# Routed rows turned by transfers inside SBUF instead of on TensorE, the second product two tiles behind, expert weights in seven pieces

## What was changed

The turn leaves TensorE. After the product of tile t, SyncE issues a transposing transfer from `rh` to `ht` inside SBUF (`turn_h`, line 551 of the changed kernel), which raises `d_ht`; `rh` and `ht` become rings of HR = 3. `ht_turn` on TensorE and `ht_out` on VectorE are gone. TensorE's loop becomes: first product of t, second product of t - 2. The copies and the store of the output move with it. The gathered rows get GR = 5 buffers and GD = 4 tiles of lead. An expert's weights come in seven transfers, four for the first product and three for the second; from the second expert on GpSimd waits for each before it issues the next. The last stage's weights come one transfer every second tile from tile 12 on, their split moves to tiles 30 to 35, and the small steps that make the last stage's addresses to tiles 38 to 47.

```diff
-GR = 7
-GD = 6
+GR = 5
+GD = 4
+HR = 3
...
+            def turn_h(t):
+                if t == 0:
+                    eng.wait_ge(s.c_pad, HR)
+                eng.wait_ge(s.v_rh, 2 * (t + 1))
+                if t >= HR:
+                    eng.wait_ge(s.p_dn, t - HR + 1)
+                eng.dma_start(m.ht[t % HR][:], m.rh[t % HR][:], transpose=True).then_inc(s.d_ht[t % HR], 16)
+
             for t in range(ET):
                 if t + GD < ET:
                     load_g(t + GD)
-                if t == 3:
+                turn_h(t)
+                if t == 12:
                     for k in range(3):
                         eng.wait_ge(s.d_h[k], stored(NB * ITEMS - 3 + k))
-                    for c in range(HC):
-                        eng.dma_start(m.wd_raw[:, c], sw2[c]).then_inc(s.d_wd, 16)
+                if 12 <= t < 12 + 2 * HC and t % 2 == 0:
+                    eng.dma_start(m.wd_raw[:, (t - 12) // 2], sw2[(t - 12) // 2]).then_inc(s.d_wd, 16)
...
             def load_up(k, e):
                 buf = (k + 2) % EBUF
-                for cs in (slice(0, DC // 2), slice(DC // 2, DC)):
+                for n in range(DC // 2):
+                    cs = slice(2 * n, 2 * n + 2)
                     eng.dma_start(m.w_up[buf][:, cs, :],
...
+                    if k >= 1:
+                        eng.wait_ge(s.d_wup[buf], 16 * (DC // 2 * (k // EBUF) + n + 1))
...
-            def ht_out(t):
...
             def routed_product(t):
-                if t >= 2:
-                    eng.wait_ge(s.p_ht, t - 1)
+                if t >= HR:
+                    eng.wait_ge(s.d_ht[t % HR], nth(t - HR, HR))
...
             def routed_down(t, place, down_loaded):
                 eng.wait_ge(s.g_w, down_loaded)
-                eng.wait_ge(s.v_ht, t + 1)
+                eng.wait_ge(s.d_ht[t % HR], nth(t, HR))
...
-            def ht_turn(t):
...
             for t in range(ET):
                 place, up_loaded, down_loaded = plan_of(t)
                 routed_up(t, place, up_loaded)
-                if t >= 1:
-                    routed_down(t - 1, *before)
-                ht_turn(t)
-                before = place, down_loaded
-            routed_down(ET - 1, *before)
+                if t >= 2:
+                    routed_down(t - 2, *before[0])
+                before = (before + [(place, down_loaded)])[-2:]
+            routed_down(ET - 2, *before[0])
+            routed_down(ET - 1, *before[1])
```

More of the change, by code:

```diff
@@ L104, in __init__ @@
         self.p_ru, self.a_sil, self.v_rh = one("p_ru"), one("a_sil"), one("v_rh")
-        self.p_ht, self.v_ht, self.p_dn, self.a_y, self.v_y, self.d_y = (
-            one("p_ht"), one("v_ht"), one("p_dn"), one("a_y"), one("v_y"), ring("d_y", 2))
+        self.d_ht, self.p_dn, self.a_y, self.v_y, self.d_y = (
+            ring("d_ht", HR), one("p_dn"), one("a_y"), one("v_y"), ring("d_y", 2))
         self.c_pad, self.g_turn = one("c_pad"), one("g_turn")
@@ L252, in __init__ @@
         self.gt = [rt(f"gt{p}", [P, DC, P], BF16) for p in range(GR)]
-        self.rh = [rt(f"rh{p}", [P, HC * P], BF16) for p in (0, 1)]
-        self.ht = [rt(f"ht{p}", [P, HC, P], BF16) for p in (0, 1)]
+        self.rh = [rt(f"rh{p}", [P, HC * P], BF16) for p in range(HR)]
+        self.ht = [rt(f"ht{p}", [P, HC, P], BF16) for p in range(HR)]
         rl = region("rl", a1 + 57344, 7168)
@@ L671, in gpsimd_program @@
                         m.dsp[t % 2 * TOPK + k][:], None).then_inc(s.d_dsp[t % 2 * TOPK + k], 16)
[L674 to L680, removed]
+            for p in range(HR):
                 eng.memset(m.rh[p][:, HID:HC * P], 0.0).then_inc(s.c_pad, 1)
@@ L695, in gpsimd_program @@
                 load_up(k, e)
+                if k == 0:
+                    load_down(k, e)
+                    eng.wait_ge(s.d_wup[2], 16 * DC // 2)
+                    eng.sem_inc(s.g_w, 1)
+                    eng.wait_ge(s.d_wdn[2], 16 * HC // 2)
+                    eng.sem_inc(s.g_w, 1)
+                    continue
+                eng.sem_inc(s.g_w, 1)
                 if k >= EBUF:
@@ L699, in gpsimd_program @@
                 load_down(k, e)
-                loaded(k)
+                eng.sem_inc(s.g_w, 1)
             eng.wait_ge(s.d_y[0], nth(ET - 1, 2))
@@ L929, in scalar_program @@
                 routed_silu(t)
-                if t >= 1:
[L931 to L934, removed]
+                if t >= 2:
+                    y_left(t - 2)
+                    store_y(t - 2)
+                if 30 <= t < 30 + HC:
+                    wd_high(t - 30)
                 if 60 <= t < 63:
                     hidden_high(t - 60)
-            y_left(ET - 1)
-            store_y(ET - 1)
+            for t in (ET - 2, ET - 1):
+                y_left(t)
+                store_y(t)
             for t in range(3, NT):
@@ L1347, in vector_program @@
                     hidden_low(t - 60)
-            ht_out(ET - 1)
+            y_right(ET - 2)
             y_right(ET - 1)
@@ L1598, in routed_down @@
                     for i in (0, 1):
-                        ins = eng.matmul(m.pb[:, i], m.ht[t % 2][:, c, :],
+                        ins = eng.matmul(m.pb[:, i], m.ht[t % HR][:, c, :],
                                          m.we[:, bass.ds(place + (DC * 2 * HID + c * D + i * 512), 512)], start=c == 0, stop=c == HC - 1)
                 ins.then_inc(s.p_dn, 1)
-            def ht_turn(t):
[L1604 to L1608, removed]
-                to = m.pd[:, 1].bitcast(BF16)
-                for c in range(HC):
-                    ins = eng.transpose(to[:, c * P:(c + 1) * P], m.rh[t % 2][:, c * P:(c + 1) * P], m.ident_b[:])
-                ins.then_inc(s.p_ht, 1)
             eng.wait_ge(s.v_plan, PLAN)
@@ L1616, in tensor_program @@
             eng.wait_ge(s.a_x2t, NT)
+            before = []
             for t in range(ET):
```

30 lines of the change are left out of this document (14 added, 16 removed).

## The computation

```
x = x + attention(layernorm(x), ctx, Wq, bq, Wk, bk)
xt = layernorm(x).reshape(4096, 1024)
scores = sigmoid(xt @ gate_w.T)
_, sel = top_k(scores + expert_bias, 2)            # 2 of 8 experts for each token
routed_in = xt[token of each routed row] * its score     # 8192 rows, sorted by expert
xb = routed_in.astype(bfloat16)
h = silu(xb @ w1[e].T) * (xb @ w3[e].T)            # 704 units
routed_out = h @ w2[e].T                           # back to 1024
shared = silu(xt @ sw1.T) * (xt @ sw3.T) @ sw2.T
x = x + shared with routed_out added at each row's token
```

## The kernel as it stood

| | us |
|---|---|
| median of 3 runs (1846.89 to 1847.47) | 1847.36 |
| the profiled execution | 1847.13 |
| its span, first to last instruction | 1845.5 |
| PE busy (98% of the span) | 1817.0 |
| DVE busy (43%) | 787.7 |
| ACT busy (29%) | 539.7 |
| POOL busy (11%) | 199.4 |
| routed tiles, first product to last stage | 1041.8 to 1594.0 |

### One profiled run, no edit

The page is one execution under the profiler, slowest core; times in us unless marked ns, Lnnn a source line. Parts: engine busy times, 40 slices in busy tenths (PEclk is TensorE's granted clock), DMA queues, the critical chain, the costliest instruction groups (busy, mean ns, idle before and its releaser), DMA issues.

```text
span 1845.5 us, 25872 instructions
## 1 busy us (share of the span) xinstructions
PE 1817.0 (98%) x8823; PEld 1315.2 (71%) x8823; DVE 787.7 (43%) x1361; ACT 539.7 (29%) x742; POOL 199.4 (11%) x310
## 2 busy tenths in 40 slices
PE   8899999999999999999999999999999999999999
PEld 6678888888877778778778655555555555688887
DVE  5665666666633322223234123433222223365655
ACT  5644444444324323333242012211111122111110
POOL 0101111011101101110112000000000000122221
PEclk9999999999999999999999999999999999999999
DMA  7445644447634443343245896542567762487785
GB/s 241 163 156 186 194 156 158 156 149 230 211 117 165 139 139 103 113 148 114 99 137 181 168 252 144 122 111 69 123 140 164 166 148 64 152 268 257 243 269 182
DMA packets 198615, 299.83 MB, mean 162 GB/s; under 512 B 86112, under 2 KB 128224, under 8 KB 194528
## 3 DMA queue, kind: packets, MB, share of 16 engines
q1 hardware_dynamic: 173136, 205.10, 36.9%
q0 software_dynamic: 15136, 74.46, 15.6%
q10 hardware_dynamic: 10224, 18.62, 2.7%
HBM read 207.69 MB, written 107.48 MB: 171 GB/s over the span
## 4 chain that ended last, share of the span: by engine, by line
PE 93%; DMA 2%; issue 2%; DVE 2%; ACT 1%; SPq 1%; POOL 0%; POOLq 0%; ACTq 0%; DVEq 0%
PE ps_a L1515 12%; PE ps_c L1587 12%; PE ps_b L1515 10%; PE ps_b L1599 10%; PE ps_a L1441 9%; PE ps_b L1441 9%; PE ps_a L1587 7%; PE ps_a L1641 3%; PE ps_d L1641 3%; PE ps_b L1641 3%; PE ps_c L1641 3%; PE ps_d L1415 3%; PE ps_c L1409 2%; PE ps_d L1611 1%; PE ps_a L1383 1%
## 5 line engine op out<-in xcount | busy, mean ns | idle before, releaser
L1587 PE MATMUL ps_c<-we,rt_gt 128*128 x1136 | 309.2, 354 | 2.0 <-POOLq L676 1.4
L1515 PE MATMUL ps_a<-xt,wu 128*128 128x512 f32 x1152 | 266.1, 390 | 0.0
L1515 PEld LDWEIGHTS ps_a<-xt,wu 128*128 128x128 f32 x1152 | 215.6, 188 | 44.7
L1515 PE MATMUL ps_b<-xt,wu 128*128 128x512 f32 x960 | 223.8, 392 | 0.0
L1587 PE MATMUL ps_a<-we,rt_gt 128*128 x568 | 216.0, 380 | 0.0
L1515 PEld LDWEIGHTS ps_b<-xt,wu 128*128 128x128 f32 x960 | 180.6, 189 | 38.0
L1599 PE MATMUL ps_b<-we,rt_ht 128*128 x852 | 195.5, 379 | 1.5 <-DVE rt_ht L1300 1.1
L1587 PEld LDWEIGHTS ps_c<-we,rt_gt 128*128 128x128 bf16 x1136 | 111.1, 98 | 96.9 <-issue 5.0
L1599 PEld LDWEIGHTS ps_b<-we,rt_ht 128*128 128x128 bf16 x852 | 83.3, 98 | 98.3 <-issue 2.1
L900 ACT ACTIVATE rl_sil<-ps_c 128x192 f32<-128x192 f32 (+1 forms) x142 | 58.1, 461 | 311.9 <-PE ps_a L1587 311.9
L1309 DVE TENSOR_TENSOR rt_rh<-rl_sil,ps_c 128x192 bf16<-128x192 f32 x71 | 25.1, 354 | 283.3 <-ACT rl_sil L900 283.3
(11 more groups left out here) (227 smaller groups left out, 2372.6 us busy)
## 6 DMA issues: line engine op xcount, KB each, us to landing
we<-in_w POOLq DMA_DIRECT2D x16, 1408.0 KB, 15.4
y_d<-rl_y ACTq DMA_DIRECT2D x71, 256.0 KB, 2.9
rows_xraw<-in_xt SPq DMA_DIRECT2D x32, 512.0 KB, 4.6
rows_xr<-in_x SPq DMA_DIRECT2D x32, 512.0 KB, 3.6
x_d<-rows_xr SPq DMA_DIRECT2D x32, 512.0 KB, 3.5
xt_d<-rows_x2t SPq DMA_DIRECT2D x32, 512.0 KB, 3.6
hid_xo<-x_d SPq DMA_DIRECT2D x32, 512.0 KB, 4.9
late_xd<-x_d SPq DMA_DIRECT2D x32, 512.0 KB, 5.0
```

What stands on the lines that cost most here:

```text
L1515: ins = eng.matmul(bank[:, i], m.wu[k][:, hw, c, :], xb[:, hx, c, :], start=first and c == 0, stop=last and c == DC - 1)
L1587: ins = eng.matmul(to, m.gt[t % GR][:, c, :], m.we[:, bass.ds(place + (c * 2 * HID + first), cols)], start=c == 0, stop=c == DC - 1)
```

## Measured

Change in run time: -1.4%.

The changed kernel takes **1821.99 us** (median of 4 runs, 1820.79 to 1822.72) against 1847.41 (1846.89 to 1847.68) for the kernel before in the same comparison: ratio **0.9862**, 95% interval 0.9845 to 0.9879. The forecast was 1824.0, its range 1818 to 1840. The profiled execution took 1821.57 us.

The account below looks back on a forecast made before the run. TensorE alone was taken as the limit of the routed tiles. From 1847.1 us, 22.7 for the routed tiles and 1.3 for the first load were subtracted, giving 1823.1; 1 us for late turns made 1824, range 1818 to 1830 (1840 with the first rival).

Parts of the forecast that it names:

- Part 1: Routed tiles: without the turn on TensorE a tile takes 7.36 us instead of 7.70, with no new wait for VectorE.
- the rival in which nothing is gained: Routed tiles: waiting for VectorE's product takes the turn's place, 0.34 us a tile returns, about 1847 us; chance 0.04.
- Part 2: Both ends of the routed tiles: head 22.1, middle 500.5, tail 7.0 us; 529.6 against 552.3, 22.7 us less.
- The half clock: Head of the routed tiles: after a wait TensorE runs at 1.2 GHz, slowing a first product; one 1.68 us loss kept.
- Part 3: First weight load: four gathers ahead instead of six start it 3.9 us earlier, gaining 1.3 us, bounds 0 and 1.35.
- Part 4: Turn as SBUF transfer: holds engines 0.95 us, lands in 3.4 against 12.9 available; hidden in quiet tiles, late under weight loads.
- The rival in which the issue from SBUF bounds the stretch: SyncE: six block issues of 1.23 us make a tile 8.9 us, about 1934 us in all; chance 0.05.
- Part 5: Expert weights in seven waited pieces: turns land within 6 to 12 us, a load takes 40, ending before the next.
- the third rival: Weight loads: turns starve, landing 8.2 to 14.8 us late in seven loads, 1881 to 1928 us; chance 0.09.
- Part 6: SyncE, VectorE and last-stage weights: the rest lies beside TensorE; the last stage is unchanged and only starts earlier.
- the reserve: 1 us added to 1823.1 for turns a little late in the first loads.
- the own range: Whole kernel: 1818 us with no clock loss, irregularities or lateness, to 1830 with two clock losses and two late turns.

Follow-up runs that it names:

- the pieces alone: The kernel before, turns still on TensorE, with only the seven waited weight pieces added: 1845.85 us, ratio 1.0006 to the kernel before.
- the shorter lead: The kernel before with only five buffers for gathered rows and four tiles of lead: 1859.58 us, ratio 1.0080 to the kernel before.
- one tile behind: The changed kernel with the second product one tile behind the first instead of two: 1862.77 us, ratio 1.0085 to the kernel before.
- its repetition: The changed kernel, unaltered, timed again on one chip with two later versions: median 1820.49 us, ratio 0.9872 to the kernel before.
- quiet last weights: The changed kernel with a second set of first-product banks and the last stage's weights loaded in tiles 26 to 31: 1815.68 us, ratio 0.9836 to the kernel before.
- two bank sets: The changed kernel with a second set of first-product banks for every other tile and tile 69's second product in free banks: 1812.37 us, repeated 1812.74 us.

## Afterwards

### Why the prediction was right

The forecast was 1824 and the cause it gave is the one that the runs show. By its steps:

**Part 1, the turns leave TensorE.** Forecast 7.36 us a tile, measured 7.34. No first product between head and tail waits for VectorE, so the 0.85 us of room that the earlier trace rows gave was real, and the rival in which nothing is gained fell.

**Part 2, the ends.** Forecast 529.6 us, measured 527.6. Two terms made the difference. The half clock, of which one loss of 1.68 us was kept, did not come. It was read from one execution; the profiles of the pieces alone and of the shorter lead have the same wait at the head (1.63 us) and no half clock after it (product 1 took 4.76), so it was no fixed property of the kernel before. And 68 tiles at 7.34 are 1.2 less. Against that, the waits were a little longer: 2.0 twice for 1.79 at the head, 1.23 and 1.15 for 1.0 at the tail, 0.8 in sum.

**Part 3, the first load.** Issued 3.2 us earlier (1020.41 for 1023.65; forecast 3.9), and the wait of 1.35 at the start is gone. The start moved by 0.9 for 1.3. Both are sized by an offset: this execution was 0.6 us behind already at the first gather (1009.3 for 1008.7). Against their own first gathers the gains are 3.8 and 1.5.

**Part 4, the turn as a transfer.** It lands after 2.7 us in quiet tiles, under the gather's 3.4 that was taken. It holds the engines longer than the 0.95 forecast. The queues of four quiet tiles of the changed kernel, 1265.2 to 1294.6:

```profile
q1 hardware_dynamic: 7424, 1.84, 34.0%
q10 hardware_dynamic: 576, 1.05, 11.2%
```

34.0% of 29.4 us is 2.50 a tile for gather and turn; less the gather's 1.27 a turn holds them 1.23. That is a gather's price for six blocks in place of eight, still far under 7.34. The rival in which the issue from SBUF bounds the stretch fell with the issue of 1.217 us. The Trainium skill's figure for a block in VectorE: DVE Perf Modes, section "The three transpose paths", would have made 7.85 us for six, an estimate; measured are 2.7 from issue to landing.

**Part 5, the pieces.** The step that was mis-sized most. A piece and its gap were put at 6.3 and 5.0 us, a load at 40; measured are 6.4 to 8.6 in the load shown above, and 51 to 55 for a load. So "the longer load still ends before the next is due" failed once, for the closest two: the first products that free a buffer for the last load ended at 1470.55, the load before it landed at 1473.2, and GpSimd's timeline has the next issue only at

```profile
1475.50 0.53 POOL L658 DMA_DIRECT2D we<-in_w  x1 [7.06 <-issue]
```

It cost nothing, since TensorE never waited for weights, but that was luck, not the room that the prediction had counted. The longest landing of a turn was 9.6 us, inside the 6 to 12 foreseen, so the microsecond added for late turns was not needed. That the waits are needed, and small pieces alone do not do, was argued from the earlier trace rows and is now shown: without the waits the time was 1884.69, inside the third rival's 1881 to 1928, with six waits of 5.7 to 7.8 us and one of 11.2. That rival had put a landing's lateness at 8.2 to 14.8 in every load, and left out the slowed products; that its range held rests on two errors that offset each other.

**Part 6, the rest.** Last stage and VectorE as said. One reason was missing: the spreading of the last stage's weights is not neutral. In a row they hold SyncE at an issue, and the turn behind it: 11 us.

**The sum.** 1823.1 without the reserve, measured 1821.57: 2.0 less in the stretch, 0.4 more at the start, and 0.1 outside the span. The lower end of the own range is not what its terms give: 1824 less 1.7, 1.5 and 1.0 is 1819.8, not 1818, and of the 1.5 us of irregularities the rows give 0.9 (516.11 less 67 times 7.69, the sum of the steps). The measured 1821.99 lies inside either way.

### What to carry to other kernels

Work that one engine does between its main products can be given to the transfer queues if the wait between its issue and its use covers the landing *under load*, not the quiet one: here 2.7 us became 9.6 beside waited pieces and 26.7 beside transfers issued together, and 5.6 us of cover lost what 12.9 kept. A bulk load beside short transfers that an engine waits for should be cut and each piece waited for, since smaller pieces issued together still fill the queue; the price is a longer load, here 53 us for 27, which must fit before the next one is due. And transfers on one issuing engine stand behind each other at the issue too: a long one ahead delays the next by its issue, before any landing is counted.

### What was not expected of the hardware

**A short wait of TensorE can cost twice.** After many waits for a turn the next second product took 4.2 to 5.3 us in place of 2.75, wholly or in part at the lower clock (granted 0.50, that is 1.2 GHz, over the product of 5.30 us at 1060.44 one tile behind, 0.60 over that of 4.45 at 1332.45). Of the twelve waits of the kernel one tile behind, seven were followed by that. The length of the wait alone does not decide it: waits of 2.29 and 2.36 us were followed by it, waits of 2.74 and 2.92 were not.

**The same code differs by 3 us ahead of the routed tiles, about half of it through the clock.** Some profiles have a half-clock stretch at about 535 us, long before the routed tiles, after a wait of 1.57 us that is the same in all four executions named here. The table by stretches, 530 to 545 us, for the changed kernel and then its repetition:

```profile
530.00:545.00 15.00, 13.43 (x60) 11.02 (x59) 7.53 (x33) 8.44 (x13) 0.00 (x0) 0.89 0.33 106
```

```profile
530.00:545.00 15.00, 13.43 (x67) 11.19 (x66) 8.09 (x33) 9.51 (x13) 0.00 (x0) 1.00 0.34 106
```

Clock 0.89 and 1.00. The routed tiles begin at 1040.84 in the first and 1037.86 in the second, and the executions took 1821.57 and 1818.69 us. Not all of the 2.98 us is the clock's. TensorE's timeline at the end of the wait, again for the two:

```profile
534.68 1.13 PE L1552 MATMUL ps_c<-keep_sel,last_lgt 16*128 16x8 f32 x8 [1.57 <-ACT last_lgt L879]
533.27 1.05 PE L1552 MATMUL ps_c<-keep_sel,last_lgt 16*128 16x8 f32 x8 [1.57 <-ACT last_lgt L879]
```

The first was 1.41 us behind by then, and the other 1.57 came after it. In the version with quiet last weights the clock there was 0.77 and the start 1041.38; with two bank sets alone, 1.00 and 1037.74: of these 3.64 us 0.49 were there before and 3.15 came with the half clock. The kernel before had 0.89 there as the changed kernel did, so this does not touch the comparison of their two profiles. So 3 us between two single executions say nothing on an edit of the routed tiles here. What makes the clock fall there in some executions stays open.
